# Where three low-part splits of second-layer weights stand: beside the shared experts, or among the first layer's tiles

### What does this kernel compute?

```python
# layer 0: 14 routed and 2 shared experts, RMS norm, hidden width 256
routed = vmap(ffn)(rms_w, w1, w2);  routed_out = einsum('end,ne->nd', routed, masked)
shared = vmap(ffn)(rms_w_s, w1_s, w2_s).sum(0)
x = x + routed_out + shared
# layer 1: 32 matrices W[cat_ids], then 8 routed experts
c = einsum('bti,bio->bto', x, W[cat_ids]) + b[cat_ids]
h = silu(c @ gate_w + gate_b) * (c @ up_w + up_b)
x = x + einsum('nd,ned->...', probs_top2, h @ down_w + down_b)
```

### What was edited?

VectorE calls `split_w` beside the shared experts for experts 0 to 4 only. Those of experts 5, 6 and 7 are called ahead of steps 6, 12 and 18 of the first layer's group 0, whose VectorE loop is written out for that (steps 3 to 32, no hardware loop). The first gather on GpSimd now waits for all eight splits. ScalarE's and PE's programs stay as they were.

```diff
             def gather(l, g):
+                if l == 0 and g == 0:
+                    pool.wait_ge(s_rec1, E1)
                 if l == 1 and g == 0:
                     pool.wait_ge(s_x1, B)
...
                 if k >= 1:
                     shared_add(k - 1)
-                split_w(k)
+                if k < RAWS1:
+                    split_w(k)
                 if k < 3:
                     split0(10 + 2 * k)
                     split0(11 + 2 * k)
...
                 if g == 0:
                     for i in range(DEPTH):
                         step(i, 0)
+                if l == 0 and g == 0:
+                    for i in range(DEPTH, tm + DEPTH):
+                        if i % 6 == 0 and RAWS1 + i // 6 - 1 < E1:
+                            split_w(RAWS1 + i // 6 - 1)
+                        step(i, 0)
+                    return
                 loops = (tm - DEPTH - 1) // WRING
                 with dve.Fori(0, loops) as turn:
```

### Where does the old version spend its time?

How to read it: one execution, slowest core, us unless ns; L and a number is a source line. 1 busy time by engine, 2 the same in 40 slices (tenths; PEclk the granted TensorE clock), 3 DMA queues, 4 the chain that set the end, 5 groups by cost and what they waited for, 6 DMA issues and landing times.

```text
span 494.0 us, 12648 instructions
## 1 busy us (share of the span) xinstructions
PE 358.7 (73%) x4128; PEld 299.1 (61%) x4128; DVE 382.6 (77%) x988; ACT 277.4 (56%) x680; POOL 277.6 (56%) x278
## 2 busy tenths in 40 slices
PE   4965355596678999999949182709999999999300
PEld 1344342364567889988827151408999999999300
DVE  4565877898876889888977777645888888888982
ACT  2367836784666566656558171615767776776200
POOL 8000002888887740077777777777772067737772
PEclk9997557799799999999965555557999999999855
DMA  8999114444357999999631181135999889995552
GB/s 196 303 376 398 43 50 124 118 132 141 105 192 227 334 351 339 344 336 357 203 98 51 52 328 58 54 89 175 325 359 327 307 303 347 347 354 195 152 144 65
DMA packets 83412, 108.68 MB, mean 220 GB/s; under 512 B 10416, under 2 KB 62752, under 8 KB 83360
## 3 DMA queue, kind: packets, MB, share of 16 engines
q1 hardware_dynamic: 43760, 61.78, 35.8%
q10 hardware_dynamic: 31056, 29.39, 18.8%
q0 software_dynamic: 8544, 16.88, 11.7%
HBM read 35.08 MB, written 34.60 MB: 141 GB/s over the span
## 4 chain that ended last, share of the span: by engine, by line
PE 47%; DVE 24%; ACT 9%; issue 9%; POOL 6%; DMA 3%; ACTq 1%; POOLq 0%; DVEq 0%; SPq 0%
POOL records L428 6%; PE ps L653 5%; PE ps L654 5%; PE ps L655 5%; PE ps L632 3%; PE ps L669 3%; PE ps L671 3%; PE ps L670 3%; DVE hidden_hi L1334 2%; ACT hidden L907 2%; DVE hidden_lo L1339 2%; PE ps L484 2%; PE ps L727 2%; DVE y_rows L1348 2%; DMA expert_out<-y_rows 1%
## 5 line engine op out<-in xcount | busy, mean ns | idle before, releaser
L416 POOL DMA_INDIRECT rows<-rows_hl,slot_index x128 | 141.8, 1108 | 110.3 <-DVE slot_index L1192 71.6
L428 POOL DMA_INDIRECT records<-expert_out,slot_index x94 | 91.6, 974 | 57.9 <-DMA expert_out<-y_rows 29.8
L900 ACT COPY xt<-ps 128x512 f16<-128x512 f16 x112 | 65.6, 588 | 53.0 <-PE ps L632 36.0
L428 POOL DMA_INDIRECT xT<-expert_out,slot_index x32 | 32.2, 1008 | 38.7 <-DMA expert_out<-y_rows 29.3
L632 PE MATMUL ps<-ident,row_ring 128*128 128x128 f16 x448 | 43.6, 221 | 10.4 <-issue 9.7
L653 PE MATMUL ps<-xt,record_ring 128*128 128x256 f16 x172 | 48.0, 279 | 1.9 <-ACT xt L900 1.3
L654 PE MATMUL ps<-xt,record_ring 128*128 128x256 f16 x172 | 47.9, 279 | 0.0
L655 PE MATMUL ps<-xt,record_ring 128*128 128x256 f16 x172 | 47.8, 278 | 0.0
L653 PE MATMUL ps<-xt,hT 128*128 128x256 f16 x160 | 43.7, 273 | 1.3 <-issue 0.4
L669 PE MATMUL ps<-record_ring,hidden_hi 128*128 128x128 f16 x232 | 43.3, 219 | 1.1 <-DVE y_rows L1348 1.1
L654 PE MATMUL ps<-xt,hT 128*128 128x256 f16 x160 | 43.6, 273 | 0.0
(11 more groups left out here) (260 smaller groups left out, 1183.4 us busy)
## 6 DMA issues: line engine op xcount, KB each, us to landing
row_ring<-rows ACTq DMA_DIRECT2D x56, 256.0 KB, 3.9
expert_out<-y_rows ACTq DMA_DIRECT2D x56, 256.0 KB
record_ring<-records SPq DMA_DIRECT2D x28, 418.0 KB
hT<-records SPq DMA_DIRECT2D x26, 418.0 KB, 4.8
record_ring<-records SPq DMA_DIRECT2D x30, 256.0 KB, 3.9
hT<-records SPq DMA_DIRECT2D x28, 256.0 KB
rows<-cond_w SPq DMA_DIRECT2D x1, 3840.0 KB, 13.3
rows<-cond_w SPq DMA_DIRECT2D x1, 3584.0 KB, 21.3
```

What stands on the lines that cost most here:

```text
L416: nc.gpsimd.indirect_dma_start(rows_d[g], bass.IndirectOffsetOnAxis(ap=idx[:, l, k, b:b + 1], axis=0), hl[:, b, :], None).then_inc(s_scat[ ...
L428: nc.gpsimd.indirect_dma_start(gathered(l, b)[:, k, :], None, y_d[g], bass.IndirectOffsetOnAxis(ap=idx[:, l, k, b:b + 1], axis=0)).then_in ...
L900: nc.scalar.copy(xt[:, b, :, :].rearrange("p k s -> p (k s)"), bank16(b)[:, 0:2 * SLOTS]).then_inc(s["xt"], 1)
```

### What were the times without the change?

| what | kernel before |
|---|---|
| median of 3 runs | 494.94 us |
| profiled execution, own time | 495.85 us |
| its span, first to last instruction | 494.0 us |
| mean granted TensorE clock | 0.829 |
| PE busy | 358.7 us (73%) |
| VectorE (DVE) busy | 382.6 us (77%) |
| ScalarE (ACT) busy | 277.4 us (56%) |
| GpSimd (POOL) busy | 277.6 us (56%) |
| 180 to 190 us: PE, DVE, ACT busy; DMA share | 9.86, 8.67, 6.55 us of 10; 1.02 |
| 140 to 150 us: PE, DVE, ACT busy; DMA share | 6.33, 7.61, 4.58 us of 10; 0.73 |

### What was expected?

The prediction took the tiles to be bound by latency from y_copy through ScalarE to PE. 3 x 1.60 = 4.8 us, less about 0.4 us of slack, gave +4.4 us: 499.3 us, range 496.5 to 501.2 us.

### Faster or slower?

The kernel now needs 0.99% more time.

| what | before | after |
|---|---|---|
| median | 495.37 us (5 runs) | 500.02 us (5 runs) |
| ratio, 95% interval | | 1.0099 (1.007 to 1.0128) |
| span of the profiled execution | 494.0 us | 497.9 us |
| VectorE busy | 382.6 us | 383.3 us |
| PE busy | 358.7 us | 357.7 us |

The changed kernel is slower by 4.65 us by the medians. No engine's busy time grew by more than 0.7 us: what grew is PE's waiting.

A forecast was written before the change was run, and what follows sets the result against it.

The forecast's parts named there:

- the shared experts give nothing back: Beside the last shared experts, ScalarE and PE set the chain; removing three splits returns about 0 us, at most half a microsecond.
- a late y_copy is a late PE: At steps 6, 12 and 18, y_copy holds ScalarE's store, next input copy and PE's up product; each split pushes 1.60 us.
- The slack of 0 to 0.5 us for each split: In tile stretches where PE alone sets the pace, slack absorbs part of each split's delay, about 0.4 us in all.
- The written-out loop and GpSimd's new wait: Writing out VectorE's loop changes nothing, its instructions already standing back to back; GpSimd's wait is long fulfilled.
- The strongest way to the other side: In the tiles, PE's backlog and full DMA queues set the pace; three-tile depth hides 1.60 us delays, giving 494.4 us.

### Why was the prediction right?

The forecast was 499.3 us, slower by 4.4; measured were 500.02 us, slower by 4.65. The mechanism held and the sum came out close; two of its sizes were off, in opposite directions.

**The main cause.** Three blocks of VectorE work (the three instructions of one low-part split each, 1.53 to 1.54 us) stand directly ahead of the y_copy, the VectorE copy that empties a down product's PSUM bank, at places in the tiles where VectorE has no idle time. They pushed all later tiles back by 1.61, 1.53 and 1.54 us. With the blocks taken out of the tiles, and the loop still written out, the tiles took what they took before (+0.06 us). The same nine instructions one by one in VectorE's idle time cost 0.57 us, and one by one ahead of nine y_copies 5.04 us, nearly as much as the whole blocks (5.15 us). Whole blocks moved into places with about 0.5 us of idle time cost 3.17 us. So what decides is how much of the work stands where VectorE has no idle time, neither the amount of work nor its cutting into pieces by itself.

**That the shared experts give nothing back** held. The forecast gave 0 to 0.5 us for the three splits taken out of that stretch. In the last two rounds VectorE's waits for ScalarE and PE grew by nearly what was taken away (0.79 to 2.12 us, 0.75 to 2.35 us, for a split of 1.60 us there). The stretch from the fourth to the last shared addition took 20.85, 20.85 and 21.0 us in three kernels with the splits there, 20.6 to 21.1 us in five without; the cast of tile 3 came at 155.5 to 156.4 us in the three and at 154.8 to 156.7 us in the five.

**That a late y_copy is a late PE** held, but the carrier was only half told. The forecast named ScalarE's queue: the y_copy, the issue of the result's store, the copy of the next input, PE's up product. The trace after shows PE stopped first at the down product, by the bank itself (1.22, 1.05 and 0.96 us), and by ScalarE's queue only for the 0.39, 0.47 and 0.54 us that remained. Still the queue was what made it last: with the store issued one step later in both kernels the splits cost 1.07 us over the one without them (87.82 to 88.89 us), instead of 5.15.

**The slack of 0 to 0.5 us for each split** is the term that missed. The sum was 3 x 1.60 = 4.8 us, less 0.4 us of slack. The 1.60 us is the length of a split beside the shared experts; among the tiles its middle instruction gives way to the next one after 0.33 us instead of 0.40, and the three blocks took 1.53, 1.54 and 1.54 us, 4.61 us in all. The jumps add up to 4.68 us, so nothing of the blocks was absorbed, not even at the third split, where PE had been 99% busy (9.86 of 10 us) in the kernel before. The rows of the kernel before could have told it: at the three steps ScalarE issued the store 0.17, 0.16 and 0.17 us after the y_copy's end, and copied the next input 0.17, 0.25 and 0.23 us after the issue's end; in the kernel after it was 0.17, 0.16 and 0.17, and 0.16, 0.25 and 0.23 us. The path had no room in it before the change, although the profile puts ScalarE's idle time there down to PE's transposes (1.34 us at the first step). The slack was taken 0.4 us too large and the blocks 0.19 us too long (4.8 against 4.61 us); that the second error took back half of the first is luck.

From tile 3 to tile 57 the cost is 5.15 us, 0.47 us of it in tiles without a split. The medians show 4.65 us. The profiled kernel after reached tile 3 earlier than the kernel before, by 0.47 us, and where tile 3 starts differs by up to 1.9 us between the kernels; the time behind the last tile was 247.5 to 250.2 us among kernels that change nothing there.

**The written-out loop and GpSimd's new wait** cost nothing, as forecast: +0.06 us for the loop alone, and the first gather started at 214.0 us (209.1 before), long after the last split at about 185 us.

**The strongest way to the other side**, that the three-tile depth hides a delay of 1.60 us, fell: single instructions ahead of the y_copy, with 0.33 us to the next one's start, still cost 0.33 to 0.34 us each. The depth (VectorE copies out the result of tile i-3 in the step in which it casts tile i) is there for the down product's input, but the y_copy has two PSUM banks and ScalarE's queue behind it. The full DMA queues did not set the pace either: their share fell from 1.02 to 0.85 between 180 and 190 us when PE was held up, and issuing the stores one step later made the tiles 1.81 us shorter with the same transfers.

**Breaking up, and the length of one instruction.** The Trainium skill, page "Perfetto Trace Analysis", section "Optimizing Scalar/DVE Operations", says that where these engines are not saturated but cause bubbles on others, breaking up instructions may let work be completed sooner. The runs agree only in part, for a block of three instructions set one by one: in idle time the work cost 0.57 us, ahead of the y_copies 5.04 us. The Trainium skill, page "VectorE: DVE Perf Modes", section "The TRN2 errata", gives (N + 151) / 0.96 ns for a float32 add and 691 ns at N = 512. This case's trace agrees for a subtraction of that size, the low part of the hidden values, with 694 ns on average; the next instruction starts 0.61 us after its start, and it is this shorter time that a block adds to VectorE's program.

### What carries over to other kernels?

These rules are drawn from this one kernel. Idle time of an engine is worth something only where it lies. Before work is moved to an engine "with 15% to spare", look in the timeline for the instruction in front of which it actually waits, and put the work there, in pieces no longer than the wait; ahead of an instruction that others wait for, with no idle time at that place, it cost its full length here, down to pieces of 0.33 us. A DMA issue that waits for a late result in the queue of a compute engine makes every delay of that result one of the engine's next work too: let it stand one step later, where its wait is over (here the same splits then cost 1.07 instead of 5.15 us).

### What did the runs show of the hardware that was not expected?

Nothing of the chip itself. Of this pipeline, that PE can be 99% busy (9.86 of 10 us between 180 and 190 us) and still have no slack against VectorE: the delay of 1.54 us there was lost in full. The kernel before with the stores issued one step later, meant only for comparison, made the tiles 1.81 us shorter (89.63 to 87.82 us); its ScalarE loop is written out too, and the share of that was not tried. In the median of the whole kernel (ratio 0.9985, 0.9956 to 1.0015) this is not told from nothing.
